# Expert rows scattered with accumulation onto the output, weighed out of PSUM, in a fused AdaLN attention and mixture-of-experts kernel

**Profile.** The page is one execution under the profiler, slowest core; times in us unless marked ns, Lnnn a source line. Parts: engine busy times, 40 slices in busy tenths (PEclk is TensorE's granted clock), DMA queues, the critical chain, the costliest instruction groups (busy, mean ns, idle before and its releaser), DMA issues. The chain is left out here.

```text
span 1530.9 us, 32046 instructions
## 1 busy us (share of the span) xinstructions
PE 1325.0 (87%) x12328; PEld 882.7 (58%) x12328; DVE 1000.0 (65%) x1776; ACT 989.5 (65%) x1143; POOL 631.4 (41%) x657
## 2 busy tenths in 40 slices
PE   5668999999999999999513999999999999999940
PEld 2423344444444443334313888888888888888830
DVE  5856566666666664222385787777777877877738
ACT  2566887777787778998013667666666666676632
POOL 3644567777777773111324123223222233232124
PEclk9779999999999999999555999999999999999975
DMA  3100000000000000000246456657667566567436
GB/s 109 64 7 8 8 22 22 25 29 29 28 27 29 25 22 22 22 25 23 64 135 220 161 219 235 245 195 248 229 211 252 209 227 253 192 241 238 132 127 223
DMA packets 108950, 183.80 MB, mean 120 GB/s; under 512 B 7732, under 2 KB 82484, under 8 KB 108856
## 3 DMA queue, kind: packets, MB, share of 16 engines
q1 hardware_dynamic: 101368, 162.05, 30.6%
q0 software_dynamic: 7488, 20.46, 4.2%
HBM read 159.66 MB, written 22.82 MB: 119 GB/s over the span
## 5 line engine op out<-in xcount | busy, mean ns | idle before, releaser
L384 ACT ACTIVATE EX<-psS 128x1024 f32<-128x1024 f32 x512 | 502.3, 1025 | 124.7 <-PE psS L763 121.1
L1437 PE MATMUL psG<-xh,wh 128*128 128x256 f16 x1248 | 342.3, 274 | 3.4 <-issue 2.0
L1437 PE MATMUL psG<-xh,wl 128*128 128x256 f16 x1248 | 342.3, 274 | 0.0
L1437 PE MATMUL psG<-xl,wh 128*128 128x256 f16 x1248 | 342.3, 274 | 0.0
L791 PE MATMUL psO<-EX,V 128*17 128x256 f32 x4096 | 273.5, 385 | 0.0
L1318 DVE SCALAR_TENSOR_TENSOR wl<-wf,wh 128x2048 f16<-128x2048 f32 x117 | 266.8, 2281 | 0.0
L1110 ACT ACTIVATE wh<-wf 128x2048 f16<-128x2048 f32 x117 | 223.6, 1912 | 0.0
L1131 ACT ACTIVATE sg<-psG 128x512 f32<-128x512 f32 x156 | 93.2, 597 | 177.2 <-PE psG L1437 177.2
L763 PE MATMUL psS<-QT,KT 64*128 64x512 f16 x1024 | 195.0, 390 | 12.9 <-ACT EX L384 5.9
L1172 POOL TENSOR_TENSOR gate<-cnt 128x1 f32<-128x1 f32 x39 | 9.5, 244 | 408.8 <-DVE come L1359 399.4
L1421 PE MATMUL psY<-wh,hh 128*128 128x256 f16 x624 | 170.9, 274 | 2.3 <-issue 2.3
(11 more groups left out here) (195 smaller groups left out, 1897.2 us busy)
## 6 DMA issues: line engine op xcount, KB each, us to landing
wf<-w SPq DMA_DIRECT2D x117, 1024.0 KB, 8.3
wf<-ys_dram SPq DMA_DIRECT2D x16, 512.0 KB, 5.9
xA<-x SPq DMA_DIRECT2D x32, 128.0 KB, 2.1
xC<-x SPq DMA_DIRECT2D x32, 128.0 KB, 2.3
x_dram<-x SPq DMA_DIRECT2D x32, 128.0 KB, 1.7
h_dram<-h SPq DMA_DIRECT2D x32, 128.0 KB, 1.7
X<-x_dram SPq DMA_DIRECT2D x1, 4096.0 KB, 15.0
y<-X SPq DMA_DIRECT2D x8, 512.0 KB, 3.1
```

Of the source, the lines that this page charges most:

```text
L384: nc.scalar.activation(EX[:, n % EXN, :], psS[n % 2][:].rearrange("p h q -> p (h q)"), ACT.Exp, scale=SCALE).then_inc(b_exp, 1)
L1437: mm = nc.tensor.matmul(psG[p % 2][:, g, n, :], (wh, wl)[a][:, u, n, k * F + f * P:k * F + (f + 1) * P], (xh, xl)[b][:, u, k, :], start=(k ...
```

**Timings so far.**

| | before |
|---|---|
| median of three runs | 1530.9 us |
| the profiled execution's own time | 1532.69 us |
| its span in the trace | 1530.9 us |
| mean granted TensorE clock | 0.93 |
| PE busy | 1325.0 us (87%) |
| DVE busy | 1000.0 us (65%) |
| ACT busy | 989.5 us (65%) |
| POOL busy | 631.4 us (41%) |
| DMA moved | 183.8 MB |

**Computes.**

```python
# x: [4, 1024, 256]; mod gives six vectors of 256 for each of the 4 batches
ga, gb = (sign(g) * maximum(abs(g), 0.25) for g in (ga, gb))
h = layernorm(x) * (1 + ca) + sa
x = x + ga * attention(h)                    # 16 heads of 16, 1024 keys
h = layernorm(x) * (1 + cb) + sb
logits = h @ gate_w                          # 8 experts
mult, sel = sparse_mixer(logits)             # top 2 and a factor for each
w = sum over the two of mult at the chosen expert
g = silu(einsum('th,ehf->etf', h, w1)) * einsum('th,ehf->etf', h, w3)
x = x + gb * einsum('etf,efh,te->th', g, w2, w)
```

**Modification.** x1 is stored into the output itself, and the expert rows are added to it by accumulating indirect DMAs; padding rows are left out by a bounds check. VectorE, not ScalarE, empties psY and multiplies each row with its factor and its row of gb; factors and gb rows are gathered by GpSimd one block ahead, from mult_dram and from gb_dram, where gb is written out per token during attention. A scatter waits until the one before it has landed. The last section (read back, weigh, add, store) and the loads of X1 and gbB are gone. The sign and floor arithmetic on the gates moves from the start of attention into its first body.

```diff
-    ys_dram = nc.dram_tensor("ys_dram", (2 * B * S + BLOCKS * ROWS, D), F32, kind="Internal").ap()
+    gb_dram = nc.dram_tensor("gb_dram", (B * S, D), F32, kind="Internal").ap()
+    mult_dram = nc.dram_tensor("mult_dram", (2 * B * S, 1), F32, kind="Internal").ap()
+    out_rows = out.rearrange("b s d -> (b s) d")
...
-            x1_v = x1_dram.rearrange("(g p) d -> p g d", p=P)
+            x1_v = out_rows.rearrange("(g p) d -> p g d", p=P)
...
+                if 1 <= w.b <= B:
+                    sp.dma_start(gb_dram[(w.b - 1) * S:w.b * S, :], m6[0, w.b - 1, GB:GB + 1, :].to_broadcast([S, D])).then_inc(gb_st, 16)
...
 @block.sync (experts)
-            sp.dma_start(gbB[:], m6[:, :, GB, :].to_broadcast([P, B, D])).then_inc(s_in, 16)
-            sp.dma_start(X1[:], rows(x1_dram)).then_inc(s_x1, 16)
...
 @block.scalar (experts)
-                    if p == 0 and reused(i, 2):
-                        out_rows(u, i - 2)
...
 @block.gpsimd (experts)
+            def factors(v, b):
+                pool.wait_ge(l_of, b + 1)
+                if reused(b, 2):
+                    pool.wait_ge(m_y, b + 1)
+                pool.wait_ge(gate_mr, b + 1)
+                nc.gpsimd.tensor_tensor(gate[:, 2 + v:3 + v], cnt[:, 0:1], cnt[:, 0:1], ALU.add).then_inc(gate_mr, 1)
+                for r in range(RC):
+                    nc.gpsimd.indirect_dma_start(mrow[:, v, r:r + 1], None, mult_dram,
+                                                 bass.IndirectOffsetOnAxis(ap=of[:, v, 1, r:r + 1], axis=0)).then_inc(s_mr[v], 16)
+                    nc.gpsimd.indirect_dma_start(gr[:, v, r, :], None, gb_dram,
+                                                 bass.IndirectOffsetOnAxis(ap=of[:, v, 0, r:r + 1], axis=0)).then_inc(s_gr[v], 16)
+            def scatter(v, b):
+                pool.wait_ge(l_go, b + 1)
+                pool.wait_ge(m_y, b + 3)
+                if reused(b, 1):
+                    pool.wait_ge(s_ys[1 - v], 16 * RC * ((b + v) // 2))
+                pool.wait_ge(gate_out, b + 1)
+                nc.gpsimd.tensor_tensor(gate[:, 4 + v:5 + v], cnt[:, 0:1], cnt[:, 0:1], ALU.add).then_inc(gate_out, 1)
+                for r in range(RC):
+                    nc.gpsimd.indirect_dma_start(out_rows, bass.IndirectOffsetOnAxis(ap=go[:, v, r:r + 1], axis=0),
+                                                 yr[:, v, r, :], None, bounds_check=B * S - 1, oob_is_err=False,
+                                                 compute_op=ALU.add).then_inc(s_ys[v], 16)
...
             def body(u, i, more):
+                if reused(i, 1):
+                    if isinstance(i, int) and i == 1:
+                        pool.wait_ge(s_mult, 16)
+                    factors(1 - u, i - 1)
+                if reused(i, 2):
+                    scatter(u, i - 2)
                 if ahead(i, 2):
                     gather(u, i + 2)
-                if reused(i, 2):
-                    scatter(u, i - 2)
...
 @block.vector (experts)
+            def out_rows(v, b):
+                dve.wait_ge(m_y_ps, b + 3)
+                dve.wait_ge(s_mr[v], 16 * RC * (b // 2) + 16 * RC)
+                dve.wait_ge(s_gr[v], 16 * RC * (b // 2) + 16 * RC)
+                if reused(b, 2):
+                    dve.wait_ge(s_ys[v], 16 * RC * (b // 2))
+                for r in range(RC):
+                    ins = nc.vector.scalar_tensor_tensor(out=yr[:, v, r, :], in0=psY[v][:, r, :], scalar=mrow[:, v, r:r + 1],
+                                                         in1=gr[:, v, r, :], op0=ALU.mult, op1=ALU.mult)
+                ins.then_inc(m_y, 1)
...
                     (in body, after the instruction that makes hf)
+                    if p == 0 and reused(i, 2):
+                        out_rows(u, i - 2)
+                    if p == 0 and reused(i, 1):
+                        of_list(1 - u, i - 1)
```

More of the change, by code:

```diff
@@ L49 @@
 ROUND = 1.5 * 2.0 ** 23
-END = 4
-ENDS = NT // END
-YB = 4
 WS = 64.0
@@ L58, in adaln, with attention @@
     mod_dram = nc.dram_tensor("mod_dram", (B, 6 * D), F32, kind="Internal").ap()
-    x1_dram = nc.dram_tensor("x1_dram", (B * S, D), F32, kind="Internal").ap()
     h2_dram = nc.dram_tensor("h2_dram", (B * S, D), F32, kind="Internal").ap()
-    ys_dram = nc.dram_tensor("ys_dram", (2 * B * S + BLOCKS * ROWS, D), F32, kind="Internal").ap()
+    gb_dram = nc.dram_tensor("gb_dram", (B * S, D), F32, kind="Internal").ap()
+    mult_dram = nc.dram_tensor("mult_dram", (2 * B * S, 1), F32, kind="Internal").ap()
+    out_rows = out.rearrange("b s d -> (b s) d")
     with ExitStack() as whole:
         LG = whole.enter_context(nc.sbuf_tensor("LG", [P, NT, E], F32))
-        attention(nc, x, qkv_wT, qkv_b, out_wT, out_b, cT, wmod, gate_w, ident, ident16, rope, mod_dram, x1_dram, h2_dram, LG)
-        experts(nc, w1, w2, w3, ident, below, counts, mod_dram, x1_dram, h2_dram, ys_dram, LG, out)
-def attention(nc, x, qkv_wT, qkv_b, out_wT, out_b, cT, wmod, gate_w, ident, ident16, rope, mod_dram, x1_dram, h2_dram, LG):
+        attention(nc, x, qkv_wT, qkv_b, out_wT, out_b, cT, wmod, gate_w, ident, ident16, rope, mod_dram, out_rows, h2_dram, gb_dram, LG)
+        experts(nc, w1, w2, w3, ident, below, counts, h2_dram, gb_dram, mult_dram, LG, out_rows)
+def attention(nc, x, qkv_wT, qkv_b, out_wT, out_b, cT, wmod, gate_w, ident, ident16, rope, mod_dram, out_rows, h2_dram, gb_dram, LG):
     with ExitStack() as ctx:
@@ L205, in attention @@
         h2_st = [sem(f"h2_st{u}") for u in range(2)]
+        gb_st = sem("gb_st")
         c_h2T_ps = sem("c_h2T_ps")
@@ L298, in _ @@
                 reload(t)
+            for t in range(5, TPB + 2):
+                reload(t)
             sp.wait_ge(mod_ready, 6)
@@ L306, in _ @@
                 sp.dma_start(xC[:, u, :], x_v[:, u, :]).then_inc(s_xC[u], 16)
-            for t in range(5, TPB + 2):
-                reload(t)
-            x1_v = x1_dram.rearrange("(g p) d -> p g d", p=P)
+            x1_v = out_rows.rearrange("(g p) d -> p g d", p=P)
             h2_v = h2_dram.rearrange("(g p) d -> p g d", p=P)
             for w in ALL:
+                if 1 <= w.b <= B:
+                    sp.dma_start(gb_dram[(w.b - 1) * S:w.b * S, :], m6[0, w.b - 1, GB:GB + 1, :].to_broadcast([S, D])).then_inc(gb_st, 16)
                 if w.norm is not None:
@@ L326, in _ @@
                 sp.wait_ge(h2_st[u], 16 * NT // 2)
+            sp.wait_ge(gb_st, 16 * B)
         @block.scalar
@@ L483, in mod_rows, with mod_gates @@
                 ins.then_inc(mod_ready, 1)
-                dve.wait_ge(mod_ready, 1)
+            def mod_gates(k):
+                dve.wait_ge(mod_ready, k + 1)
                 m4 = mod.rearrange("b (s d) -> b s d", s=4)
[L486 to L495, removed]
+                if k == 0:
+                    ins = nc.vector.tensor_scalar(sgn, m4[:, 0::3, :], 0.0, 2.0, ALU.is_ge, ALU.mult)
+                elif k == 1:
+                    nc.vector.tensor_scalar(m4[:, CB - GA, :], m4[:, CB - GA, :], 1.0, None, ALU.add)
+                    ins = nc.vector.tensor_scalar(sgn, sgn, -1.0, None, ALU.add)
+                elif k == 3:
+                    ins = nc.vector.tensor_scalar(m4[:, 0::3, :], m4[:, 0::3, :], 0.25, None, ALU.max)
+                else:
+                    ins = nc.vector.tensor_tensor(m4[:, 0::3, :], m4[:, 0::3, :], sgn, ALU.mult)
+                ins.then_inc(mod_ready, 1)
             def gates():
@@ L633, in body @@
                     turned(turn, 0)
+                if w.b == 0:
+                    mod_gates(0)
                 if o is not None:
@@ L640, in body @@
                     add_v(w.proj)
+                if w.b == 0:
+                    mod_gates(1)
                 split_group(1)
@@ L659, in body @@
                     squares(w.rope)
+                if w.b == 0:
+                    mod_gates(2)
                 if w.proj is not None:
                     add_qk(w.proj)
+                if w.b == 0:
+                    mod_gates(3)
+                    mod_gates(4)
                 split_group(3)
@@ L719, in _ @@
             for w in ALL:
-                if w.b == 2:
+                if w.b == 3:
                     gates()
@@ L922, in _, with experts @@
                     beside(w, m)
-def experts(nc, w1, w2, w3, ident, below, counts, mod_dram, x1_dram, h2_dram, ys_dram, LG, out):
+def experts(nc, w1, w2, w3, ident, below, counts, h2_dram, gb_dram, mult_dram, LG, out_rows):
     with ExitStack() as ctx:
@@ L934, in experts @@
         NE = [P, NT, E]
-        X1 = sb("X1", [P, NT, D])
-        gbB = sb("gbB", [P, B, D])
         eye = sb("eye", [P, P])
@@ L957, in experts @@
         token = sb("token", [P, 2, LIST, 2, TILES_B], F16)
-        listf = sb("listf", [P, 4, TILES_B])
-        lists = sb("lists", [P, 2, TILES_B + 2 * RC], mybir.dt.uint32)
-        gate = sb("gate", [P, 4])
+        listf = sb("listf", [P, 5, TILES_B])
+        lists = sb("lists", [P, 3, TILES_B + 2 * RC], mybir.dt.uint32)
+        gate = sb("gate", [P, 6])
```

(96 more changed lines are left out.)

**Effect.** New time over old: 1.018, so slower.

The changed kernel takes 1558.4 us (median of four runs, 1551.8 to 1561.5) against 1530.3 us before: a ratio of 1.018, 95% interval 1.015 to 1.021. It is slower, clear of the noise; whether by more or less than 2% the interval leaves open. The profiled execution spans 1550.0 us and so lies at the lower edge of its runs.

The account below looks back on a forecast made before the run. TensorE was taken to set the pace in the expert loop at 16.2 us a body, with GpSimd's late row gather stretching bodies: 1530.9 - 55 + 73 = 1549 us. Predicted 1548 us, range 1478 to 1580.

Parts of the forecast that it names:

- GpSimd stands while VectorE makes wl: Expert loop: GpSimd is held up during VectorE's three 2.28 us wl operations per body; an issue took 3.04 us, usually 0.97.
- The gather goes out 18 us after the body's first hf: Expert loop: second row gather issued some 18 us after first hf instead of 1.4, landing 6.7 us later; PE wants it at 20.6.
- the lateness, 4.2 us: Expert loop: the row gather comes 4.2 us late for PE, shared by two bodies, about 2.1 us each.
- 35 bodies at 2.1 us, 73 us: Expert loop: lateness of about 2.1 us per body over 35 bodies costs 73 us, more than the 55 gained.
- Eight issues at a pitch of 1.3 us: GpSimd in the expert loop: eight indirect issues per body instead of four, at a pitch of 1.3 us.
- The tail, 48 us: Behind the expert loop: the 56 us tail goes, the end comes at 1483 after the last matmul (about 1474.7), saving 48 us.
- The start, 2 and 5 us: Before the loop: dropped gate load saves 2 us at routing; gate arithmetic moved behind the first projections saves 5 us.
- The way to the other side: Expert loop: wl holds GpSimd little or gathers land in 3 us, PE never waits, end 1476 to 1490 us; faster 0.40.

**Why the prediction came out right, and where its steps were off.**

The main cause: in the changed kernel GpSimd issues the row gather last of eight indirect DMAs, is held up by VectorE's 2.28 us wl operations on the way, and sends it so late that TensorE waits for it in about every second body. The loop grew by 61.7 us (waits of 44.8 us, and 16.0 us of slower matmuls, most of them behind the waits) and outweighed a tail 39.7 us shorter. With the gather put first and nothing else changed, the kernel took 1488.4 us against 1531.1 before the change. The loss needs three things together: the late place, the long wl and the long issues. It also went with wl cut to 128 columns (1484.3 us), and nearly with a scatter that does not accumulate and so issues faster (1495.7 us).

Point by point:

- *GpSimd stands while VectorE makes wl.* Read from three instructions ahead of the loop, and shown: with wl cut to 128 columns the issues ran through and the kernel took 1484.3 us. In another form of the same length the operation held GpSimd as before (1553.8 us). By the Trainium skill's page "SBUF — State Buffer", section "SBUF: two separate sides", the two engines share a pair of ports, which a VectorE operation with two SBUF inputs, if it starts first, takes for its whole length against a GpSimd operation that reads SBUF. The trace agrees in this direction: wl reads wf and wh, and issues beginning inside it last up to 3.3 us. By the Trainium skill's page "DMA: Bandwidth & Descriptors", section "SWDGE vs HWDGE vs iDMA", GpSimd writes the descriptors of its DMAs into SBUF itself. That is a write, and the rule before it is on reads; an indirect issue here also has its row numbers in SBUF (come, of, go). Which part of an issue is held, no run here takes apart.
- *The gather goes out 18 us after the body's first hf (VectorE's first product of a body, the time mark here) and lands 6.7 us later; the lateness, 4.2 us, is shared by two bodies.* Measured in the body read here: 17.0 and 6.5 us, so TensorE stood 2.8 us. Most bodies alternate between 16.2 and 18.6 to 22.0 us, as the sharing has it.
- *35 bodies at 2.1 us, 73 us.* The loop lost 61.7 us in the profiled run, but not by this sum. The waits came to 44.8 us, 2.2 us on average and not 4.2. The sum had no term for the clock: behind eight of the 20 waits it was granted at half, about 1.6 us each time, and TensorE was busy 16.0 us longer in all. A lateness put too high stood in for the missing term; that is luck.
- *Eight issues at a pitch of 1.3 us.* This step failed. A scatter issue with accumulation takes 1.6 us of GpSimd, not 1.0. With the plain scatter, which has the pitch assumed, the body's second row gather began 13.5 us after the first hf and not 18, and the kernel took 1495.7 us: the second scatter issue began 0.13 us ahead of a wl and ran through. Two errors met, issues taken too short and the holding around them taken some 4.5 us too long. With about one us of other work on GpSimd added to that, it took 1556.0. The prediction had the right sign with an incomplete reason: without the longer issues the change would have been a gain.
- *The tail, 48 us.* It gave 39.7. The end was put 8 us after the last matmul (1474.7, by the trace 1474.1, to 1483); measured are 18.7 us (1531.3 to 1550.0). The last landing is at 1542.3, 11 us after that matmul. In the other 7.7 us, up to the end, the trace shows no work. With the gather first it is the same: 10.3 us from the start of the last issue to the end, against 10.4 here. What takes them wasn't tried.
- *The start, 2 and 5 us.* Together they gave 2.9 us. Routing waited 3.2 us for its inputs instead of 6.1, so the gate load gave that much. The 5 us of gate arithmetic did not arrive. Attention's first exponential began 4.3 us earlier (93.3 instead of 97.6), but two bodies later that was gone, with one wait of TensorE of 2.2 us that no releaser in the trace explains. Writing the gb rows in bodies 9 to 12 of attention instead of 1 to 4 gave 3 us on top of the gather-first kernel, within overlapping intervals; what takes those 4 us stays open.
- *The way to the other side,* wl holding little or gathers landing in 3 us, did not come; its time, 1476 to 1490 us, is where three kernels without the late gather lie (1484.3, 1485.3, 1488.4).

**What to carry to other kernels.**

Before adding issues to an engine with half its time free, write down for each transfer when it goes out and when it is needed; put the one with a consumer on the critical path first, as its place in the queue, not the engine's busy share, sets the time. Where two engines hold each other up, do it with the exact start of each instruction: here 0.9 us more on GpSimd moved the kernel by 60 us, because it decided whether an issue begins just ahead of a long VectorE operation or just inside it. A wait of the pacing engine is to be priced with what its clock does behind it. A shortened tail can be weighed by its rows, but what replaces it has its own serial waits.

**What the hardware showed that was not expected.**

- An indirect DMA issue that begins inside a wl operation lasts 1.9 to 3.3 us; one that begins 0.13 us ahead of it takes its normal 1.00 us. This holds over the whole loop of the changed kernel: all 71 issues that begin inside a wl last 1.89 to 3.28 us, and of the 70 that begin within their own length ahead of one none lasts longer than 1.64. VectorE shows no delay from GpSimd: wl took 2281 ns on average before and 2280 after, with GpSimd three times as busy beside it in the loop (508 us of 675 against 158 of 613).
- Shorter operations with two SBUF inputs seem to hold GpSimd as well: with the gather first, a gate add at 1062.71 took 0.60 us instead of 0.19 beside an hl that ran from 1062.57 to 1063.26; that hl is the cause is read from the overlap alone.
- An accumulating indirect scatter of 128 rows of 1 KB takes 1.6 us of GpSimd (median 1627 ns) against 1.0 for a plain one; its landing, 3.9 us in the median from issue, is not long.
- A wait of TensorE can cost more than itself. Behind 2.80 us of standing the granted clock was 0.50 and matmuls started every 0.21 us for some 3.4 us. It fell behind eight of the 20 waits and stayed full behind the other twelve.
